# Normalisation scalars of three stages made for seven tiles at once, and one addition moved to GpSimd

**Trace summary.** How to read it: one execution, slowest core, us unless ns; L and a number is a source line. 1 busy time by engine, 2 the same in 40 slices (tenths; PEclk the granted TensorE clock), 3 DMA queues, 4 the chain that set the end, 5 groups by cost and what they waited for, 6 DMA issues and landing times. The chain is left out here.

```text
span 4112.1 us, 85427 instructions
## 1 busy us (share of the span) xinstructions
PE 3232.5 (79%) x20257; PEld 2744.8 (67%) x20257; DVE 3231.3 (79%) x12476; ACT 2083.2 (51%) x4904; POOL 2425.1 (59%) x2972
## 2 busy tenths in 40 slices
PE   2999999999588888599999739992006777677786
PEld 1999999999577777477777527771004666566675
DVE  4677787788677777477777789996668999888887
ACT  0344444444377777566555416664443666554444
POOL 1878888888366566366666213335771333477776
PEclk7999999999799999799999869996558999899999
DMA  1576665554334544355555228886775888767775
GB/s 57 101 121 122 124 123 123 123 123 123 122 142 180 180 180 180 118 149 147 147 146 147 75 78 251 253 254 194 224 218 176 266 267 262 240 209 224 223 234 175
DMA packets 567390, 699.01 MB, mean 170 GB/s; under 512 B 95498, under 2 KB 509478, under 8 KB 556908
## 3 DMA queue, kind: packets, MB, share of 16 engines
q1 hardware_dynamic: 431852, 519.22, 41.3%
q0 software_dynamic: 78592, 122.93, 14.4%
q10 hardware_dynamic: 56448, 51.41, 3.7%
HBM read 493.09 MB, written 257.72 MB: 183 GB/s over the span
## 5 line engine op out<-in xcount | busy, mean ns | idle before, releaser
L838 PE MATMUL bank<-mlp_x_high,w 128*128 128x256 f32 x1568 | 439.3, 280 | 0.0
L839 PE MATMUL bank<-mlp_x_low,w 128*128 128x256 f32 x1568 | 438.9, 280 | 0.0
L840 PE MATMUL bank<-mlp_x_high,w 128*128 128x256 f32 x1568 | 438.6, 280 | 0.0
L1270 PE MATMUL bank<-w_res,main_xT 128*128 128x256 f32 x1560 | 405.8, 391 | 0.0
L899 ACT CAST mlp_x_high<-bank 128x512 fp32r<-128x512 f32 x196 | 114.9, 586 | 573.0 <-PE bank L851 570.2
L1886 POOL TENSOR_TENSOR sc_res<-sc_rows,bl_all 128x256 f32<-128x256 f32 x196 | 151.0, 770 | 333.2 <-ACT sc_rows L659 333.2
L1707 POOL TENSOR_TENSOR gc_msg<-gc_h,score 128x256 f32<-128x256 f32 x196 | 121.4, 619 | 366.2 <-PE bank L1748 225.7
L2024 PE MATMUL bank<-w_gcn,gn_aggT 128*128 128x256 f32 x784 | 226.9, 414 | 112.1 <-DVE gn_y L2061 111.6
L1270 PEld LDWEIGHTS bank<-w_res,main_xT 128*128 128x128 f32 x1560 | 274.6, 196 | 48.1 <-issue 3.2
L838 PEld LDWEIGHTS bank<-mlp_x_high,w 128*128 128x128 f32 x1568 | 295.3, 188 | 0.0
L840 PEld LDWEIGHTS bank<-mlp_x_high,w 128*128 128x128 f32 x1568 | 294.7, 188 | 0.0
(11 more groups left out here) (455 smaller groups left out, 11884.8 us busy)
## 6 DMA issues: line engine op xcount, KB each, us to landing
main_xin<-x SPq DMA_DIRECT2D x39, 1280.0 KB
out<-main_y SPq DMA_DIRECT2D x39, 1280.0 KB
x_src<-mlp_xs SPq DMA_DIRECT2D x196, 128.0 KB
state<-mlp_rows SPq DMA_DIRECT2D x196, 128.0 KB
gs_xs<-x_src SPq DMA_DIRECT2D x196, 128.0 KB
h_src<-gs_h SPq DMA_DIRECT2D x196, 128.0 KB
gc_h<-h_src SPq DMA_DIRECT2D x196, 128.0 KB
gc_own<-state SPq DMA_DIRECT2D x196, 128.0 KB, 3.2
```

Source lines behind the costliest of these rows:

```text
L838: pe.matmul(out_ap, high, x_high[:, q, c, :], start=c == 0, stop=False)
L839: pe.matmul(out_ap, high, x_low[:, q, c, :], start=False, stop=False)
L840: ins = pe.matmul(out_ap, low, x_high[:, q, c, :], start=False, stop=c == 2 * FC - 1)
L1270: pe.matmul(to, xT[:, k.body_slot, w, c, :], m.w_res[:, c, :], start=c == 0, stop=False)
```

**Timings so far.**

| what | value |
|---|---|
| median of three runs | 4108.95 us |
| profiled execution, its own time | 4114.06 us |
| its span in the profile | 4112.1 us |
| `gat_sum`, 2600 to 2700 us: busy of 100 us | TensorE 99.87, VectorE 100.00, ScalarE 61.84, GpSimd 33.61 |
| `scalar_sum`, 3300 to 3400 us: busy of 100 us | TensorE 79.88, VectorE 100.00, ScalarE 61.76, GpSimd 34.72 |
| `gcn`, 3700 to 3800 us: busy of 100 us | TensorE 76.92, VectorE 84.98, ScalarE 47.81, GpSimd 77.19 |
| granted TensorE clock in these three | 1.00, 1.00, 0.97 of full speed |

**Computes.**

```python
def _layernorm(x, axis=-1, eps=1e-05):
    m = jnp.mean(x, axis=axis, keepdims=True)
    v = jnp.var(x, axis=axis, keepdims=True)
    return (x - m) / jnp.sqrt(v + eps)
...
    x = _layernorm(x + _L0_gnn_ref(x, ...), axis=-1)   # edge MLP, mean over edges
    x = _layernorm(x + _L1_gnn_ref(x, ...), axis=-1)   # attention with 8 heads: segment_sum(h_src * attn) + bias
    x = _layernorm(x + _L2_gnn_ref(x, ...), axis=-1)   # attention with one scalar per edge: segment_sum(h[src] * attn)
    x = _layernorm(x + _L3_gnn_ref(x, ...), axis=-1)   # GCN: segment_sum(h[src] * norm), times W, + b
```

**Modification.** The three stages use the `group_` helpers, which were in the kernel already for the first layer, in place of the `norm_` ones. The statistics are still taken tile by tile; the variance, root, reciprocal and shift are made once for the seven tiles of a ring, as 128x7 operations. The buffer of rows before normalisation, y, becomes two rings; the lags of all that follows the normalisation grow by seven or eight tiles. In `gat_sum` the matmul that added the own row is gone; ScalarE copies the sum into a small buffer, and GpSimd adds the own row to it. The helpers:

The diff, cut to its core:

```diff
@@ -1669,7 +1669,7 @@
 
 def gat_sum(nc, d, m):
 
-    names = ["sel_done", "weigh_done", "agg_done", "carry_done", "sum_done", "y_done", "zero_done", "k_done"] + NORM_SEMS
+    names = ["sel_done", "weigh_done", "agg_done", "carry_done", "sum_done", "copied", "y_done", "zero_done", "k_done"] + GROUP_SEMS
     ctx, s = phase(nc, "gat_sum", names, ["h_in", "own_in", "state_out"], [("key_in", 2)])
     with ctx:
         def sb(name, shape, dt=F32):
@@ -1677,8 +1677,8 @@
         key, same, cont = sb("key", [P, 2, RING * P + 1]), sb("same", [P, RING, P]), sb("cont", [P, RING, P])
         h, own, msg = sb("h", [P, RING, FEAT]), sb("own", [P, RING, FEAT]), sb("msg", [P, 2, FEAT])
         aggT, junk = sb("aggT", [P, 2, FC, P]), sb("junk", [P, 2, FEAT])
-        y, rows = sb("y", [P, RING, FEAT]), sb("rows", [P, RING, FEAT])
-        v = norm_space(sb)
+        total, y, rows = sb("total", [P, 2, FEAT]), sb("y", [P, 2, RING, FEAT]), sb("rows", [P, RING, FEAT])
+        v = group_space(sb)
         p_agg, p_y = m.bank[0:2], m.bank[2:4]
 
         with nc.Block() as block:
@@ -1690,7 +1690,7 @@
                     if k := tile_at(g, u, 3):
                         hold(sp, s.weigh_done, k.t - (RING - 1))
                         sp.dma_start(h[:, k.slot, :], tile_rows(m.h_src, k.t)).then_inc(s.h_in[k.slot], 16)
-                        hold(sp, s.sum_done, k.t - (RING - 1))
+                        hold(sp, s.y_done, k.t - (RING - 1))
                         sp.dma_start(own[:, k.slot, :], tile_rows(m.state[1], k.t)).then_inc(s.own_in[k.slot], 16)
                 run_steps(sp, step, 3)
                 for slot in range(RING):
@@ -1708,33 +1708,38 @@
                                            h[:, k.slot, :].rearrange("p (h d) -> p h d", h=HEADS),
                                            attn.unsqueeze(2).to_broadcast([P, HEADS, HEAD_DIM]), ALU.mult)\
                             .then_inc(s.weigh_done, 1)
-                run_steps(pool, step, 5)
+                    if k := tile_at(g, u, 10):
+                        hold(pool, s.copied, k.t + 1)
+                        hold(pool, s.own_in[k.slot], 16 * (k.turn + 1))
+                        hold(pool, s.rows_done, k.t - (2 * RING - 1))
+                        pool.tensor_tensor(y[:, k.half, k.slot, :], total[:, k.pair, :], own[:, k.slot, :], ALU.add)\
+                            .then_inc(s.y_done, 1)
+                run_steps(pool, step, 10)
 
             @block.scalar
             def _(act):
                 def step(g, u):
-                    if k := tile_at(g, u, 14):
+                    if k := tile_at(g, u, 22):
                         hold(act, s.rows_done, k.t + 1)
                         act.dma_start(tile_rows(m.state[2], k.t), rows[:, k.slot, :]).then_inc(s.state_out[k.slot], 16)
-                    if k := tile_at(g, u, 13):
+                    if k := tile_at(g, u, 21):
                         wait(act, s.state_out[k.slot], 16 * k.turn)
                         wait(act, s.k_done, k.t - (RING - 1))
-                        norm_rows(act, s, v, rows[:, k.slot, :], y[:, k.slot, :], k)
-                    if k := tile_at(g, u, 11):
-                        norm_root(act, m, s, v, k)
+                        group_rows(act, s, v, rows[:, k.slot, :], y[:, k.half, k.slot, :], k)
+                    if (k := tile_at(g, u, 13)) and k.slot == RING - 1:
+                        group_root(act, m, s, v, k)
                     if k := tile_at(g, u, 9):
                         act.wait_ge(s.sum_done, k.t + 1)
-                        act.copy(y[:, k.slot, :], p_y[k.pair][:, 0:FEAT]).then_inc(s.y_done, 1)
-                run_steps(act, step, 14)
+                        wait(act, s.y_done, k.t - 1)
+                        act.copy(total[:, k.pair, :], p_y[k.pair][:, 0:FEAT]).then_inc(s.copied, 1)
+                run_steps(act, step, 22)
 
             @block.tensor
             def _(pe):
                 def step(g, u):
                     if k := tile_at(g, u, 8):
-                        wait(pe, s.y_done, k.t - 1)
+                        wait(pe, s.copied, k.t - 1)
                         pe.matmul(p_y[k.pair][:, 0:FEAT], m.ones3[:], m.bias_parts[:], start=True, stop=False)
-                        pe.wait_ge(s.own_in[k.slot], 16 * (k.turn + 1))
-                        pe.matmul(p_y[k.pair][:, 0:FEAT], m.ident[:], own[:, k.slot, :], start=False, stop=False)
                         pe.wait_ge(s.carry_done, k.t + 1)
                         for c in range(FC):
                             ins = pe.matmul(p_y[k.pair][:, c * P:(c + 1) * P], aggT[:, k.pair, c, :], m.ident[:],
@@ -1756,25 +1761,33 @@
                 dve.wait_ge(s.zero_done, 1)
 
                 def step(g, u):
-                    if recip := tile_at(g, u, 12):
-                        norm_recip(dve, s, v, recip)
-                    if k := tile_at(g, u, 14):
+                    over = tile_at(g, u, 14)
+                    over = over if over and over.slot == RING - 1 else None
+                    last = tile_at(g, u, 12)
+                    last = last if last and last.slot == RING - 1 else None
+                    if over:
+                        group_recip(dve, s, v, over)
+                    if last:
+                        group_gap(dve, s, v, last)
+                    if k := tile_at(g, u, 22):
                         wait(dve, s.k_done, k.t - 1)
                         dve.wait_ge(s.rows_done, k.t + 1)
                         dve.scalar_tensor_tensor(junk[:, k.pair, :], rows[:, k.slot, :], 1.0, m.k_row[:], ALU.mult, ALU.mult,
                                                  accum_out=col(m.k_dst, k.t)).then_inc(s.k_done, 1)
-                    if stats := tile_at(g, u, 10):
-                        dve.wait_ge(s.y_done, stats.t + 1)
-                        norm_stats(dve, s, v, y[:, stats.slot, :], stats)
-                    if recip:
-                        norm_shift(dve, s, v, recip)
+                    if over:
+                        group_shift(dve, s, v, over)
+                    if last:
+                        group_square(dve, s, v, last)
+                    if k := tile_at(g, u, 11):
+                        dve.wait_ge(s.y_done, k.t + 1)
+                        group_stats(dve, s, v, y[:, k.half, k.slot, :], k)
                     if k := tile_at(g, u, 7):
                         carry_over(dve, s, aggT, cont, p_agg, k, FC, s.sum_done)
-                    if stats:
-                        norm_aggregate(dve, s, v, stats)
+                    if last:
+                        group_var(dve, s, v, last)
                     if k := tile_at(g, u, 5):
                         select(dve, m, s, key, same, cont, k)
-                run_steps(dve, step, 14)
+                run_steps(dve, step, 22)
...
@@ -1880,29 +1893,29 @@
             @block.gpsimd
             def _(pool):
                 def step(g, u):
-                    if k := tile_at(g, u, 13):
+                    if k := tile_at(g, u, 20):
                         hold(pool, s.rows_done, k.t + 1)
                         hold(pool, s.res_out[k.slot], 16 * k.turn)
                         pool.tensor_tensor(res[:, k.slot, :], rows[:, k.slot, :], m.res_bias[:], ALU.add).then_inc(s.res_done, 1)
-                run_steps(pool, step, 13)
+                run_steps(pool, step, 20)
 
             @block.scalar
             def _(act):
                 def step(g, u):
-                    if k := tile_at(g, u, 14):
+                    if k := tile_at(g, u, 21):
                         hold(act, s.scaled, k.t + 1)
                         act.dma_start(tile_rows(m.state[3], k.t), z[:, k.slot, :]).then_inc(s.state_out[k.slot], 16)
-                    if k := tile_at(g, u, 13):
+                    if k := tile_at(g, u, 20):
                         wait(act, s.state_out[k.slot], 16 * k.turn)
                         act.wait_ge(s.rows_done, k.t + 1)
                         act.activation(z[:, k.slot, :], rows[:, k.slot, :], ACT.Copy, scale=col(m.dinv_end, k.t)).then_inc(s.scaled, 1)
-                    if k := tile_at(g, u, 12):
+                    if k := tile_at(g, u, 19):
                         wait(act, s.res_done, k.t - (RING - 1))
                         wait(act, s.scaled, k.t - (RING - 1))
-                        norm_rows(act, s, v, rows[:, k.slot, :], y[:, k.slot, :], k)
-                    if k := tile_at(g, u, 10):
-                        norm_root(act, m, s, v, k)
-                run_steps(act, step, 14)
+                        group_rows(act, s, v, rows[:, k.slot, :], y[:, k.half, k.slot, :], k)
+                    if (k := tile_at(g, u, 11)) and k.slot == RING - 1:
+                        group_root(act, m, s, v, k)
+                run_steps(act, step, 21)
 
             @block.tensor
             def _(pe):
...
@@ -1931,33 +1944,41 @@
                 dve.wait_ge(s.zero_done, 1)
 
                 def step(g, u):
```

(96 more changed lines are left out.)

**Outcome.** Run time went up by 0.88%.

The changed kernel takes 4144.75 us (median of four runs, 4140.15 to 4152.06); before it is 4108.45 us in the same comparison (4105.15 to 4110.39). The ratio is 1.0088 with a 95% interval of 1.0075 to 1.0101: 36 us slower. The profiled execution took 4144.94 us, and its span is 4143.0 us. The forecast was 44 us faster.

What follows compares the result with a forecast made beforehand. The prediction took VectorE to bound `gat_sum` and `scalar_sum`, and GpSimd `gcn`. Gains of 20 us in `gat_sum`, 18 in `scalar_sum` and 6 in `gcn` made 44 us, giving 4065 us, between 4035 and 4092 in 8 of 10 cases.

Steps and rivals of the forecast that it cites:

- VectorE bounds `gat_sum` and `scalar_sum`: In both stages VectorE was taken as the bound: busy 100 us of 100, with no wait before its groups.
- with the 617 ns of its weighing it is at 1.39 us of a tile of 1.82: In `gat_sum`, GpSimd's new addition, likened to one of 770 ns, plus its weighing was to fit within the tile.
- The way to slower that was named: In `gat_sum`, addition in series with weighing and matmuls: 2.04 us per tile for 1.82, ending at 4127 us; slower given 0.06.
- The grouping was priced at 0.13 us per tile: In `gat_sum` and `scalar_sum`, VectorE drops 0.22 us and regains 0.09 per tile: 25 us net in each stage.
- `scalar_sum` was forecast to gain 18 us: In `scalar_sum`, 25 us saved on VectorE over 196 tiles, with 7 us given back at the stage's end.
- `gcn` was put at 6 us of gain: In `gcn`, which hangs on GpSimd at about 2.7 us per tile: 15 us off and 9 back.
- the 15 forecast: In `gcn`, 15 us taken off, as GpSimd has only 43 us of real waits to give.
- for 9: At the end of `gcn`, 9 us put back for eight more output scatters.
- VectorE's wait for the root: In `gcn`, VectorE's 70 us of waits for the root were to mostly vanish.
- The ends of the other two stages: The deeper pipeline leaves ScalarE a whole group to normalise: 5 us back in `gat_sum`, 7 in `scalar_sum`.

**Why the prediction was wrong.**

The main cause of the loss is the 128x256 addition on GpSimd in `gat_sum`, and not because another engine waits for its result. While a GpSimd tensor operation runs, three of VectorE's instructions that work on SBUF (those that write the selection matrices `cont` and `same`, and the product written to `junk`) are held up until it has ended, and VectorE was the engine with no time to give. The kernel took 4144.75 us for 4108.45. With the addition put back on TensorE and the grouping kept it took 4046.42 us; with an addition of constants that no engine waits for put in beside that, 4158.11 us; with the addition alone, on the kernel before, 4242.66 us.

- That VectorE bounds `gat_sum` and `scalar_sum` was right: it is busy 100 us of 100 in both before the change, and what lengthened its instructions lengthened the stages.
- The failed step is "with the 617 ns of its weighing it is at 1.39 us of a tile of 1.82": the addition was weighed only against GpSimd's own time, as if its cost lay on its own engine alone. After the change GpSimd did have time left (it was busy 117 us of 200), but VectorE's `cont`, `same` and `junk` grew from 300, 274 and 399 ns to 467, 503 and 512, 0.51 us per tile, and the stage went from 1.824 to 2.243 us per tile, 82 us over all tiles. About two thirds of these longer instructions' time was held beside the addition itself; the rest was held beside the weighing, which before the change met only the end of `cont`.
- The way to slower that was named, the addition in series with the weighing and the matmuls (2.04 us per tile, 4127 us), was the wrong mechanism, though its time lies near the measured one: an addition whose result nobody waits for cost 112 us by itself.
- The grouping was priced at 0.13 us per tile. With the row's addition back on TensorE `gat_sum` took 1.728 us per tile for 1.824, 0.10 less, and there TensorE is full too, so the 0.13 can't be read off cleanly. The mechanism was right.
- `scalar_sum` was forecast to gain 18 us and gained 57. The mis-sized term is again the held-up VectorE: its `same` took a mean of 733 ns before the change inside the stage, and 334 when the stage's GpSimd addition was left out, which alone made the kernel 78 us faster. After the change it took 456 ns: the new order moved the addition out of its way in many tiles, while `cont`, at 283 before, took 359 (lines below, between 3250 and 3500 us, before and then after). That is 0.20 of the 0.32 us that a tile gained, and it came from when the two met, not from fewer operations; the 0.12 left is near the 0.13 of the forecast. The forecast had no term for the 0.20; that the new order fell out so well was luck.

```profile
L1650 DVE TENSOR_SCALAR sc_cont<-sc_key 128x128 f32<-128x128 f32 x112 | 31.6, 283 | 0.0
```

```profile
L1654 DVE TENSOR_SCALAR sc_same<-sc_key,dst_col,attn 128x128 f32<-128x128 f32 x131 | 59.7, 456 | 0.0
...
L1650 DVE TENSOR_SCALAR sc_cont<-sc_key 128x128 f32<-128x128 f32 x131 | 47.1, 359 | 0.0
```

- `gcn` was put at 6 us of gain and lost 1.4. The step was right in kind: the rate fell from 2.663 to 2.603 us per tile, 12 us over the loop for the 15 forecast, and the end behind the last tile grew by 12 us for 9. VectorE's wait for the root merely became a wait for the gathered rows, as these waits between 3680 and 4040 us show, before and then after (us in total, times, longest):

```profile
ACT gn_ax L2010 <- DMA gn_xs<-state,idx_l: 152.9, 102, 4.8
...
DVE gn_rstd L646 <- ACT gn_root L639: 52.9, 42, 3.6
```

```profile
ACT gn_ax L2031 <- DMA gn_xs<-state,idx_l: 209.6, 126, 4.2
...
DVE gn_x L2095 <- ACT gn_ax L2031: 67.0, 45, 3.2
```

- The ends of the other two stages cost what was said: 8 us in `gat_sum` for 5, 6.5 us in `scalar_sum` for 7.

What isn't settled: how the stretch would fall out with the addition elsewhere in GpSimd's order, or on ScalarE, wasn't tried. Twelve empty GpSimd instructions per tile in place of the addition cost nothing (4047.26 us for 4046.42), but how long they kept GpSimd busy wasn't measured, so that run says little. No run shows why `cont` and `same` are held up and the statistics, which also have one large operand in SBUF, are not.

**What to carry to other kernels.**

Work moved from a full engine to GpSimd isn't free where VectorE is full too: price it by the VectorE instructions that it will stand beside, not by GpSimd's idle time, and remember that what was already on GpSimd may meet other instructions of VectorE than before. An instruction whose record is much longer than the same shape elsewhere (733 ns beside 274) and that shows no wait is worth a look in the timeline at what GpSimd runs beside it. When a change of order alone gains or loses more than its instructions weigh, look for two engines that have begun, or ceased, to meet in every turn.

**What the runs showed of the hardware.**

Of VectorE's instructions in `gat_sum`, `cont` and `same` (128x128, from SBUF to SBUF) and `junk` (128x256, both large operands in SBUF) are held up when they begin while a GpSimd 128x256 tensor operation runs: `cont` and `same` ended 0.08 us after it, and a `junk` that takes 0.41 us alone took 0.96 and ended 0.28 us after it. Both GpSimd operations do this, the addition and the weighing. A `cont` that began 0.07 us before a weighing took 0.27 us, as when alone. The wait is shown as busy time of VectorE. `aggT`, with one large operand in PSUM, kept its 330 to 334 ns, and the statistics, with one operand in SBUF, their 415 to 416. GpSimd itself was hardly slowed: its weighing took 617 ns before and 644 after, between 2550 and 2750 us.

The Trainium skill, page "SBUF — State Buffer", section "Who interferes with whom", says that VectorE and GpSimd share a pair of SBUF ports under an exclusive lock, that a VectorE instruction with two SBUF inputs contends with a GpSimd instruction that reads SBUF, as do `tensor_scalar` instructions in a two-port mode, and that the one that comes second waits for the first to finish. The trace agrees, with the 0.08 us above, and with the unchanged 330 ns of `aggT`; that `cont` and `same` ran in a two-port mode is not shown by it. By this rule the forecast would have had to add up to the addition's 0.72 us, an estimate, to VectorE's tile of 1.82, and to ask anew what the weighing would meet; the trace shows 0.51 for both together.
